# GpSimd's reciprocal roots ordered by a semaphore in place of a drain

## What was changed

The multiply-add now raises a new semaphore, `var_made`, and GpSimd waits for the count of it in place of the drain; the count is kept by a Python counter while the program is built, so each of the 38 roots waits for its own constant. GpSimd enters the barrier without a drain. Behind it, each of its eight constants raises `r_const`, GpSimd waits for all eight before the one that reads another, and the readers on VectorE and TensorE wait for nine.

```diff
@@ -12,6 +12,7 @@
 
 
 from contextlib import ExitStack
+import itertools
 
 import concourse.bass as bass
 from concourse import mybir
@@ -338,6 +339,7 @@
         def high_set(n):
             return next(s for s, held in enumerate(HIGH_SETS) if n in held)
 
+        var_made = sem("var_made")
         const_made, gates_made = sem("const_made"), sem("gates_made")
         su_psum, su_copied, su_abs, su_scale, su_rounded, su_tern = (sem(n) for n in (
             "su_psum", "su_copied", "su_abs", "su_scale", "su_rounded", "su_tern"))
@@ -584,10 +586,13 @@
                                base=0, pattern=[[-1, P]], channel_multiplier=1)
             pool.drain().then_inc(const_made, 1)
 
+            roots = itertools.count()
+
             def rsqrt(dst, var, a, c, half, done):
 
-                pool.tensor_scalar(dst, var, a, c, ALU.mult, ALU.add)
-                pool.drain()
+
+                pool.tensor_scalar(dst, var, a, c, ALU.mult, ALU.add).then_inc(var_made, 1)
+                pool.wait_ge(var_made, next(roots) + 1)
                 pool.tensor_tensor(dst, dst, half, ALU.pow).then_inc(done, 1)
 
 
@@ -729,28 +734,28 @@
                     if not last_turn:
                         load_low(16, EARLY * EBLK)
             load_low(EARLY * EBLK + 6, EARLY * EBLK + LATE)
-            stage_end(pool, END_3)
-
-
-            pool.memset(strictly_lower[:], 1.0)
-            pool.memset(ones5[:], 1.0)
+
+            pool.sem_inc(stage_done, 1)
+            wait_alone(pool, stage_done, 5 * END_3)
+
+
+            pool.memset(strictly_lower[:], 1.0).then_inc(r_const, 1)
+            pool.memset(ones5[:], 1.0).then_inc(r_const, 1)
             pool.iota(iota_e[:], pattern=[[1, E]], base=0, channel_multiplier=0,
-                      allow_small_or_imprecise_dtypes=True)
+                      allow_small_or_imprecise_dtypes=True).then_inc(r_const, 1)
             pool.iota(iota_p[:], pattern=[[1, P]], base=0, channel_multiplier=0,
-                      allow_small_or_imprecise_dtypes=True)
+                      allow_small_or_imprecise_dtypes=True).then_inc(r_const, 1)
             pool.iota(iota_j[:], pattern=[[1, TILES]], base=0, channel_multiplier=0,
-                      allow_small_or_imprecise_dtypes=True)
+                      allow_small_or_imprecise_dtypes=True).then_inc(r_const, 1)
             pool.iota(code_in[:], pattern=[[0, NT], [1, K]], base=1, channel_multiplier=K,
-                      allow_small_or_imprecise_dtypes=True)
+                      allow_small_or_imprecise_dtypes=True).then_inc(r_const, 1)
             pool.iota(code_tile[:], pattern=[[K * P, NT], [0, K]], base=0, channel_multiplier=0,
-                      allow_small_or_imprecise_dtypes=True)
+                      allow_small_or_imprecise_dtypes=True).then_inc(r_const, 1)
             pool.iota(pad_row[:], pattern=[[0, 1]], base=B * S, channel_multiplier=1,
-                      allow_small_or_imprecise_dtypes=True)
-            pool.drain()
-
+                      allow_small_or_imprecise_dtypes=True).then_inc(r_const, 1)
+            pool.wait_ge(r_const, 8)
             pool.affine_select(out=strictly_lower[:], in_=strictly_lower[:], compare_op=ALU.is_gt, fill=0.0,
-                               base=0, pattern=[[1, P]], channel_multiplier=-1)
-            pool.drain().then_inc(r_const, 1)
+                               base=0, pattern=[[1, P]], channel_multiplier=-1).then_inc(r_const, 1)
             load_high(E - 1)
             load_low((E - 1) * EBLK, E * EBLK)
 
@@ -1576,7 +1581,7 @@
             dve.tensor_copy(gidx_f[:], gidx[:, :, 0:K])
             dve.drain()
             dve.reciprocal(denom[:], denom[:])
-            dve.wait_ge(r_const, 1)
+            dve.wait_ge(r_const, 9)
             for k in range(K):
                 dve.tensor_tensor(onehot[:, :, k, :], iota_e[:].unsqueeze(1).to_broadcast([P, NT, E]),
                                   cols(gidx_f[:, :, k], E), ALU.is_equal)
@@ -2173,7 +2178,7 @@
             stage_end(pe, END_3)
 
 
-            pe.wait_ge(r_const, 1)
+            pe.wait_ge(r_const, 9)
             pe.wait_ge(r_count, 1)
             flat_count = count[:].rearrange("p t e -> p (t e)")
             pe.matmul(bank(0)[:, 0:NT * E], strictly_lower[:], flat_count, start=True, stop=True)
```

## What the kernel has to compute

```python
x = x + tanh(g_xattn[0]) * L0_xattn(layernorm(x), ctx_1024, ...)   # context attention, relu
x = x + tanh(g_ffn[0]) * L0_ffn(layernorm(x), ...)                 # 2 quantised layers, 2 layernorms inside
x = x + tanh(g_xattn[1]) * L1_xattn(layernorm(x), ctx_1024, ...)   # causal + context attention, 3 layernorms
x = x + tanh(g_ffn[1]) * L1_ffn(layernorm(x), ...)                 # 8 experts of hidden size 1024, top 2
# layernorm: (x - mean) * rsqrt(var + eps) * gamma + beta
```

## Where the time went without the edit

| | before |
|---|---|
| median of 3 runs | 753.68 us |
| profiled execution, own time | 753.96 us |
| its span | 752.2 us |
| TensorE busy | 561.5 us (75%) |
| VectorE busy | 452.2 us (60%) |
| ScalarE busy | 310.8 us (41%) |
| GpSimd busy | 257.9 us (34%) |
| granted TensorE clock, mean | 0.83 |
| chain that ended last: PE, issue, DVE, POOL | 44%, 19%, 15%, 7% |

### Profiler output for the unedited kernel

One profiled execution on the slowest core, in us unless ns is written; L12 is line 12 of the kernel. 1 busy time (PEld: TensorE's weight loads), 2 busy tenths in 40 slices (PEclk: granted clock), 3 DMA queues, 4 the chain that ended last, 5 costly groups with the idle time before them and its releaser, 6 DMA issues.

```text
span 752.2 us, 13689 instructions
## 1 busy us (share of the span) xinstructions
PE 561.5 (75%) x4082; PEld 403.9 (54%) x4136; DVE 452.2 (60%) x1194; ACT 310.8 (41%) x645; POOL 257.9 (34%) x275
## 2 busy tenths in 40 slices
PE   4776574596799595897744614789999999999980
PEld 3765132253566464474632404567777878777760
DVE  3698399645665693177376555845555655555650
ACT  2666386287544232645314221313434443444330
POOL 2253342211201154324341234223444455544431
PEclk9869566599799797999756855569999999999996
DMA  7600700000000088879753456841232222232224
GB/s 265 201 2 3 109 1 0 1 0 1 0 1 1 0 135 124 113 77 109 115 89 52 57 56 106 89 147 31 45 52 43 50 42 44 46 52 42 42 30 126
DMA packets 48020, 47.00 MB, mean 62 GB/s; under 512 B 6022, under 2 KB 42090, under 8 KB 47947
## 3 DMA queue, kind: packets, MB, share of 16 engines
q0 software_dynamic: 33216, 31.36, 31.0%
q1 hardware_dynamic: 14763, 15.12, 6.1%
HBM read 49.66 MB, written 11.47 MB: 81 GB/s over the span
## 4 chain that ended last, share of the span: by engine, by line
PE 44%; issue 19%; DVE 15%; POOL 7%; ACT 6%; DVEq 3%; DMA 3%; POOLq 1%; ACTq 1%; SPq 0%
PE ps L2232 14%; PE ps L2240 7%; PE ps L1766 6%; PE ps L2242 5%; PE ps L2017 3%; POOL rstd L591 2%; DVE EWS L1320 2%; POOL EWS L597 2%; DVE EWS L1322 2%; DVE EWS L1311 1%; POOL EWS L603 1%; PE ps L1953 1%; PE ps L2216 1%; DMA res<-in_x_dram 1%; PE ps L2189 1%
## 5 line engine op out<-in xcount | busy, mean ns | idle before, releaser
L2232 PE MATMUL ps<-xT,EWS 128*128 128x128 bf16 x1872 | 158.2, 221 | 4.5 <-DVE xT L1677 3.2
L2232 PEld LDWEIGHTS ps<-xT,EWS 128*128 x1872 | 131.1, 98 | 42.2 <-issue 6.4
L1147 ACT ACTIVATE hid<-ps,expert_b 128x128 f32<-128x128 f32 x312 | 84.9, 383 | 108.0 <-PE ps L2232 108.0
L770 POOL DMA_INDIRECT sum_rows<-rows_out,dst_now x39 | 66.6, 1709 | 116.1 <-DVE src_now L1687 95.6
L2240 PE MATMUL ps<-EWS,hid 128*128 x263 | 99.3, 380 | 2.0 <-DVE hid L1696 1.6
L2242 PE MATMUL ps<-EWS,hid 128*128 x312 | 85.0, 273 | 4.0 <-issue 1.1
L1677 DVE COPY xT<-ps 128x512 bf16<-128x512 bf16 x39 | 16.5, 424 | 74.9 <-PE ps L2216 74.9
L761 POOL DMA_INDIRECT rows_in<-split_rows,src_now x39 | 41.2, 1056 | 33.9 <-DVE src_now L1687 23.2
L1696 DVE TENSOR_TENSOR hid<-hid 128x1024 bf16<-128x1024 f32 x39 | 48.0, 1230 | 3.9 <-issue 1.4
L2046 PE MATMUL ps<-ident,acc 128*128 128x128 f32 x64 | 12.6, 361 | 47.5 <-DVEq L1437 23.0
L1766 PE MATMUL ps<-VP,EWS 128*128 128x333 f32 x144 | 45.1, 459 | 2.2 <-ACT EWS L998 2.2
(11 more groups left out here) (275 smaller groups left out, 1137.5 us busy)
## 6 DMA issues: line engine op xcount, KB each, us to landing
EWS<-in_L_ffn_W_dram POOLq DMA_DIRECT2D x64, 256.0 KB, 8.1
res<-in_x_dram SPq DMA_DIRECT2D x4, 512.0 KB, 9.0
res<-EWS POOLq DMA_DIRECT2D x4, 512.0 KB, 9.7
acc<-f2b_s POOLq DMA_DIRECT2D x4, 512.0 KB, 7.2
split_rows<-EWS SPq DMA_DIRECT2D x4, 512.0 KB, 5.1
sum_rows<-res SPq DMA_DIRECT2D x4, 512.0 KB, 4.2
EWS<-in_L_ffn_w_dram SPq DMA_DIRECT2D x1, 1024.0 KB, 10.3
stage_in<-in_L_ffn_w_dram SPq DMA_DIRECT2D x1, 1024.0 KB, 12.3
```

What stands on the lines that cost most here:

```text
L770: pool.indirect_dma_start(out=sum_rows, out_offset=bass.IndirectOffsetOnAxis(ap=dst_now[:, u:u + 1], axis=0), in_=rows_out[:, u, :], in_of ...
L1147: last = act.activation(hid[:, v, m * P:(m + 1) * P], bank(2 + 2 * v + m // 4)[:, (m % 4) * P:(m % 4 + 1) * P], ACT.Gelu_apprx_tanh, bias= ...
L2232: last = pe.matmul(dst, lhsT, rhs, start=(n == 0), stop=(n == len(terms) - 1))
```

## Expected

VectorE's 38.6 us of waits for roots were taken to set the end; less 1.3, 3.2 and 3.1, with 287 us capped at 4.3, about 30 remained; less 4 to 5 for new waits, 728 us, range 717 to 742.

## Measured

Run time went down by 4.2%.

The changed kernel takes 723.29 us (median of four runs, 721.99 to 724.63), the kernel before beside it 754.84 us (752.78 to 757.79). The ratio is 0.9579, with a 95% interval of 0.954 to 0.9619: 31.5 us less. The profiled execution's span is 722.9 us, where it was 752.2.

The account below looks back on a forecast made before the run.

Parts of the forecast that it names:

- That the variance would not wait for the transfers: On GpSimd before the power: the variance completes without waiting for transfers, so stalls behind them, 53.4 us, shrink to a few tenths.
- The way to the other side: At the roots: power or variance completion waits as the drain did; semaphores add 38 times about 0.1; about 755 us (within 0.5%: 0.05).
- Beside the causal attention of batch 1: Stretch with batch 0's norms beside it: at most 4.3 us around 287 us, nothing for the wait at 359 us.
- the stall at 287 us: GpSimd's 12.02 us before a power starting at 287.12 us; claimed worth at most TensorE's own wait, 4.3 us.
- the one at 359 us: VectorE's wait for a root at 359 us, 3.2 us, subtracted because TensorE was busy during it.
- The last attention turn: VectorE feeds TensorE there, so its waits for roots set the end; less the root's own work, nearly 20 us.
- discount of 4 to 5: 4 to 5 us off for new waits: bias-adding transfer, ScalarE's negated weight copies before the next root, split store before the barrier.
- The stall in front of the first root: In the last attention turn, VectorE's wait for the first root less the root's own work: 7.6 us.
- The three later stalls of this turn: In the last attention turn, VectorE's later waits for roots less the root's own work: 1.8, 2.0 and 8.2 us.
- The first block: The first row's stall in the setup, counted in full at 6.2 us rather than 9.3.
- Barrier and constants: GpSimd's constants and its drain at the barrier: worth about nothing, because SyncE's store was last to reach the barrier.

## Afterwards

### Why the prediction was right, and where its terms were off

**The main cause.** On GpSimd the drain between the variance and the power lasted until the transfers that the engine had issued before it had landed. Without it the kernel takes 31.5 us less (754.84 to 723.29 us). With the semaphore and explicit waits for the landing of all transfers issued so far it took 751.7 us, beside 756.5 for the kernel before, and GpSimd stood idle in front of the power for 52.1 us, with the drains for 53.4. With the roots alone changed and the other drains kept the ratio was 0.9567, that of the whole change 0.9579.

**That the variance would not wait for the transfers, and a semaphore on it neither: right.** This was read from the variance running in 0.48 us behind twelve transfers. After the change the power starts 0.08 us behind it at the same place. The Trainium skill, GPSIMD Engine Reference, section Instruction dispatch, says the same of the semaphore: completion means that the instruction's own data have landed, and gates what waits on its semaphore; the trace agrees as far as those 0.08 us go, since the completion did not wait for the transfers. The way to the other side, a power or a completion of the variance that itself waits for the transfers, did not come: no idle time is left in front of the power at all.

**The sum: 26 us forecast (728), 31.5 measured; right in direction and within the range, but by terms that erred both ways.** That the total came so near is in part luck: one term was some 11 us too low, two were some 8 and 3 too high, and 4 to 5 had been taken off.

- *Beside the causal attention of batch 1, 4.3 us forecast; about 15 measured.* This is the term that carried the error. With the drains put back in this stretch alone the kernel took 741.0 us beside 756.5, a ratio of 0.978 against the change's 0.958, and from the first transposition of batch 1's probabilities to batch 0's gate logits it took 84.1 us, as before the change, and not 71.2. The prediction priced the stall at 287 us by TensorE's own wait, 4.3 us, and wrote off the one at 359 us because TensorE was busy during it. Two things were missing. Behind the wait the matmuls ran slower: the granted clock of the next 14 us was 0.73, and is 1.00 now that TensorE does not stop there; transpositions took 1.97 us and take 1.04. By 301 us the wait had cost TensorE 7.9 us. And the stall at 359 us was only put off: VectorE normalised late, ScalarE copied late, TensorE waited 2.80 us for the copy, and its 32 gate products then took 6.83 us where they take 3.71 now.
- *The last attention turn, nearly 20 us forecast before a discount of 4 to 5; about 11 measured.* With the drains back there alone the kernel took 735.6 us beside 756.5, a ratio 0.014 above the change's. The stall in front of the first root came in full, 7.5 us at TensorE's next transpositions against 7.6 forecast. Then 5.5 were given back: TensorE waited 7.0 us for ScalarE, which stood at four negations of weights that had not landed and copied TensorE's rows behind them. The discount had named these negations, but in front of the next root, and at 4 to 5 us for all its causes. They stood in front of a copy that TensorE needs; the next root came late too, by way of the bias transfer, which waited 11.6 us for the same copy, and VectorE waited 4.4 us for it. The three later stalls of this turn were forecast at 12.0 us and brought 9.1 in the profiled runs: from TensorE's first products after that copy to its last transpositions but one it was 43.9 us and is 34.9. With that copy put ahead of the negations TensorE's wait is 1.5 us and the kernel takes 719.8 us beside 758.3, a ratio of 0.948.
- *The first block, 6.2 us forecast; about 3 by the traces.* The first hidden row starts 6.8 us sooner, but in the profiled run TensorE's next stretches ran at a lower granted clock, as the windows below show. That the change brings this about is not shown: with the explicit waits the first row stalls for 6.0 us as well, and the clock from 165 to 180 us was 0.77 there, as in the changed kernel, and 1.00 in the kernel before. With the drains back in the first block alone the kernel took 729.8 us beside 756.5, a ratio of 0.965 against 0.958 with overlapping intervals, so the size stays uncertain.
- *Barrier and constants, nothing forecast; about 1 us in one trace.* Before the change the store of SyncE was the last at the barrier, as the prediction said. With the roots alone changed the stretch in front of the barrier is short, and GpSimd, with its drain there, is the last, 7.7 us after it issued its last transfers; VectorE then waited 1.3 us at the barrier, and 0.2 with the whole change.

Windows of the kernel before and of the one after, the same two stretches of work in the first block (the clock is the third figure from the end):

```profile
140.00:157.00 17.00, 12.35 (x53) 5.82 (x55) 5.21 (x18) 7.66 (x13) 1.28 (x2) 0.70 0.00 1
170.00:182.00 12.00, 10.59 (x39) 4.73 (x40) 4.94 (x10) 7.54 (x14) 1.05 (x1) 1.00 0.01 1
```

```profile
133.00:152.00 19.00, 14.58 (x52) 6.88 (x54) 5.39 (x19) 7.40 (x12) 1.35 (x2) 0.55 0.00 1
166.00:180.00 14.00, 13.51 (x39) 5.75 (x40) 4.30 (x7) 6.91 (x12) 0.94 (x1) 0.76 0.01 1
```

The clock is 0.55 in place of 0.70 and 0.76 in place of 1.00, with nearly the same matmuls in them (53 and 52, then 39 in both). Of the 6.8 us gained ahead of the first, 1.7 are left behind the second.

### What to carry to other kernels

A drain on the engine that issues transfers is not a short fence between two small instructions: look in the trace at idle time without a releaser between a drain and the next instruction, and compare it with when the engine's earlier transfers land. Order the two by the first one's own semaphore. When you price a stall, follow it to the engine that feeds the end: one that seems covered may be put off to a later copy, a wait of TensorE can also slow the matmuls behind it, and rows that are ready earlier may find the engine that copies them waiting for a transfer, so let its program do the urgent copy first.

### What the hardware showed that was not expected

The drain on GpSimd lasted as long as waits for the landing of its transfers, with differences of 0.1 to 0.9 us at the four longest stalls: 12.02 us behind twelve transfers of 256 KB, 11.43 with the explicit waits. GpSimd is not counted as busy in it, and the profile names no cause.

A multiply-add of 128x4 elements on GpSimd took 0.19 us in the median and 1.28 us beside a tensor-tensor operation of VectorE. Timelines of the two engines after the change:

```profile
423.75 1.28 POOL L594 TENSOR_SCALAR rstd<-moments 128x4 f32<-128x4 f32 x1 [4.92 <-DVEq L1177]
```

```profile
423.75 1.22 DVE L1476 TENSOR_TENSOR EWS<-acc,EWS 128x1024 bf16<-128x1024 f32 x1
```

Both start at once, and the small one ends 0.06 us behind the large one. The Trainium skill, GPSIMD Engine Reference, section Specifications, says that the two engines share their memory interfaces and that VectorE's operations with two SBUF inputs contend with GpSimd; this pair agrees, and no run here isolated it.
